# A decoder on one core: value tiles moved between two stages, query sums and LoRA splits reordered

## What was changed

Twelve value tiles move from the mix to the products, where 14 stand ahead of the transposes and 10 behind them; the square root stands between the ninth and the tenth eviction, and the sine between the nineteenth and the twentieth. The values are stored with the head innermost, and the mix keeps its scores in PSUM. In the queries, VectorE sums group u before it scales group u - 1, with two buffers of squares. In LoRA, the slot products move into routing's block, the splits of the weights into the slots' block, and the choice weights to the end of VectorE's stream there.

```diff
-SOLVE_TILES, ROUTED_TILES, PRODUCT_TILES = 30, (10, 6), 12
+SOLVE_TILES, ROUTED_TILES, PRODUCT_TILES = 30, (10, 6), 24
...
# feature_products
+    EARLY, NORM, SINE = 14, 9, 19
...
-            for x in range(PRODUCT_TILES):
+            for x in range(EARLY):
                 made.product(pe, x, 0)
...
                 last.then_inc(s.feat, 1)
+            for x in range(EARLY, PRODUCT_TILES):
+                made.product(pe, x, 0)
...
-            for x in range(PRODUCT_TILES):
+            for x in range(EARLY):
+                if x == NORM:
+                    act.wait_ge(s.ssqm, 1)
+                    nc.scalar.activation(norm[:], ssqm[:], ACT.Sqrt).then_inc(s.norm, 1)
                 made.evict(act, x, PRODUCT_TILES)
-            act.wait_ge(s.ssqm, 1)
-            nc.scalar.activation(norm[:], ssqm[:], ACT.Sqrt).then_inc(s.norm, 1)
...
-            act.wait_ge(s.ready, 2)
-            nc.scalar.activation(k.feat[:], near[:], ACT.Sin).then_inc(s.sined, 1)
+            for x in range(EARLY, PRODUCT_TILES):
+                if x == SINE:
+                    act.wait_ge(s.ready, 2)
+                    nc.scalar.activation(k.feat[:], near[:], ACT.Sin).then_inc(s.sined, 1)
+                made.evict(act, x, PRODUCT_TILES)
...
-                nc.vector.tensor_tensor(k.vals[:, p, :], ps[0:PT, p, QKH * AD:], brow[:, QKH * AD:], ALU.add)\
+                nc.vector.tensor_tensor(k.vals[:, p, :].rearrange("q (d h) -> q h d", d=AD),
+                                        ps[0:PT, p, QKH * AD:].rearrange("q (h d) -> q h d", d=AD),
+                                        brow[:, QKH * AD:].rearrange("q (h d) -> q h d", d=AD), ALU.add)\
                     .then_inc(s.biased, 1)
# feature_mix
-        score = sb(nc, ctx, "fm_score", [PT, 2, AH, AHKV])
+        score = ps[0:PT, 0:2, 0:AH * AHKV].rearrange("q s (h g) -> q s h g", h=AH)
...
-                                        k.vals[:, p, :].rearrange("q (h d) -> q d h", d=AD).unsqueeze(1)
+                                        k.vals[:, p, :].rearrange("q (d h) -> q d h", d=AD).unsqueeze(1)
# grouped_queries
-        sq = sb(nc, ctx, "gq_sq", [PT, 512])
+        sq = sb(nc, ctx, "gq_sq", [PT, 2, 512])
...
-                    if u >= 1:
-                        act.wait_ge(s.ssq, u)
-                    nc.scalar.square(sq[:], ps[0:PT, u % 4, :]).then_inc(s.squared, 1)
+                    if u >= 2:
+                        act.wait_ge(s.ssq, u - 1)
+                    nc.scalar.square(sq[:, u % 2], ps[0:PT, u % 4, :]).then_inc(s.squared, 1)
...
+            for u in range(QUADS + 1):
+                if u < QUADS:
+                    sums(u)
+                if u:
+                    scale(u - 1)
# route
             last.then_inc(s.product, 1)
+            if pe_work is not None:
+                pe_work(pe)
# routed_lora
+        weights = ((w1s, w1), (b1xs, b1x))
...
+        def tokens_high(act):
+            nc.scalar.copy(k.xs[:, 0], k.xnT[:]).then_inc(s.high, 1)
+
+        def tokens_low(pool):
+            nc.gpsimd.memset(z[:], 0.0).then_inc(s.zeroed, 1)
+            pool.wait_ge(s.high, 1)
+            nc.gpsimd.tensor_tensor(k.xs[:, 1], k.xnT[:], k.xs[:, 0], ALU.subtract).then_inc(s.low, 1)
...
+        def slot_products(pe):
+            pe.wait_ge(s.a1_in, 16)
+            for p in range(PAIRS):
+                for c in range(CC):
+                    last = nc.tensor.matmul(psv[:, p, :], k.xnT[:, c, p * PT:(p + 1) * PT], a1[:, c, :],
+                                            start=(c == 0), stop=(c == CC - 1))
+            last.then_inc(s.slot_product, 1)
...
+                  awaited=(s.loaded, 16 * (len(operands) - 1)), pool_work=tokens_low, act_work=tokens_high,
+                  pe_work=slot_products)
+            lora_slots(nc, k, psv, z, s.slot_product, weights_high, weights_low)
```

More of the change, by code:

```diff
@@ L1157, in route @@
 def route(nc, k, tag, norm_tag, weight, bias, experts=8, loads=(), awaited=None,
-          pool_work=None, act_work=None, keep=None):
+          pool_work=None, act_work=None, pe_work=None, keep=None):
     N = PAIRS * experts
@@ L1890, in _, with sums @@
                                            op0=ALU.mult, op1=ALU.mult).then_inc(s.weight, 1)
-            for u in range(QUADS):
+            def sums(u):
                 if u == QUADS // 2:
@@ L1897, in _ @@
                     dve.wait_ge(s.mean, u - 1)
-                nc.vector.tensor_reduce(ssq[:, u % 2, :], quad(sq[:]), AX.X, ALU.add).then_inc(s.ssq, 1)
+                nc.vector.tensor_reduce(ssq[:, u % 2, :], quad(sq[:, u % 2]), AX.X, ALU.add).then_inc(s.ssq, 1)
                 dve.wait_ge(s.ssq, u + 1)
@@ L1903, in _, with scale @@
                     .then_inc(s.mean, 1)
+            def scale(u):
                 dve.wait_ge(s.rms, u + 1)
@@ L2345, in grouped_attention, with lora_slots @@
         grouped_softmax(nc, k, t, pre)
-def lora_slots(nc, k, a1):
+def lora_slots(nc, k, psv, z, s_product, split_high, split_low):
     ER = E1 * R1
@@ L2353, in lora_slots @@
         chosen = sb(nc, ctx, "ls_chosen", [PT, 2, PAIRS, E1])
-        z = sb(nc, ctx, "ls_z", [PT, 2, PAIRS, 128])
-        ps = pb(nc, ctx, "ls_ps", 1)
         pt = pb(nc, ctx, "ls_pt", 4)
-        s = sems(nc, ctx, "ls", "product onehot chosen weight scaled zeroed masked turned copied low summed")
+        s = sems(nc, ctx, "ls", "onehot chosen weight scaled masked turned copied low summed")
         block = ctx.enter_context(nc.Block())
-        psv = ps[0:PT, 0, :].rearrange("q (p n) -> q p n", p=PAIRS)
         @block.gpsimd
         def _(pool):
-            nc.gpsimd.memset(z[:], 0.0).then_inc(s.zeroed, 1)
+            split_low(pool)
         @block.tensor
         def _(pe):
[L2367 to L2371, removed]
             for m in range(2):
@@ L2382, in _ @@
         def _(act):
+            split_high(act)
             for n in range(4):
@@ L2391, in _ @@
                 nc.vector.tensor_scalar(k.onehot[:, m], k.rank[:], float(m), None, ALU.is_equal).then_inc(s.onehot, 1)
[L2392 to L2401, removed]
+            dve.wait_ge(s.onehot, 2)
+            dve.wait_ge(s_product, 1)
             for m in range(2):
@@ L2415, in _ @@
                                         ALU.subtract).then_inc(s.low, 1)
+            for m in range(2):
+                nc.vector.tensor_tensor(chosen[:, m], k.onehot[:, m], k.prob[:], ALU.mult).then_inc(s.chosen, 1)
+                dve.wait_ge(s.chosen, m + 1)
+                nc.vector.tensor_reduce(k.wchoice[:, m, :], chosen[:, m], AX.X, ALU.add).then_inc(s.weight, 1)
+                nc.vector.tensor_scalar_mul(k.onehotw[:, m], chosen[:, m], LSCALE).then_inc(s.scaled, 1)
+            dve.wait_ge(s.weight, 2)
+            nc.vector.tensor_tensor(k.wsum[:], k.wchoice[:, 0, :], k.wchoice[:, 1, :], ALU.add).then_inc(s.summed, 1)
 def lora_mlp(nc, k, w1s, b1xs, b1, w2a2, b2x, b2):
@@ L2560, in routed_lora @@
         b2 = sb(nc, ctx, "rl_b2", [PT, HID])
-        s = sems(nc, ctx, "rl", "loaded high low")
+        s = sems(nc, ctx, "rl", "a1_in loaded slot_product zeroed high low")
         operands = ((a1, "l_a1"), (w1, "l_w1"), (b1x, "l_b1x"), (b1, "l_b1"), (w2a2, "l_w2a2"), (b2x, "l_b2x"),
                     (b2, "l_b2"))
[L2566 to L2571, removed]
+        weights = ((w1s, w1), (b1xs, b1x))
@@ L2572, in high_parts, with weights_high, weights_low @@
+        def tokens_high(act):
[4 more added lines that the diff above has]
+            nc.gpsimd.tensor_tensor(k.xs[:, 1], k.xnT[:], k.xs[:, 0], ALU.subtract).then_inc(s.low, 1)
+        def weights_high(act):
+            for parts, src in weights:
                 nc.scalar.copy(parts[:, 0], src[:]).then_inc(s.high, 1)
-        def low_parts(pool):
-            for n, (parts, src) in enumerate(to_split):
-                pool.wait_ge(s.high, n + 1)
+        def weights_low(pool):
+            for n, (parts, src) in enumerate(weights):
+                pool.wait_ge(s.high, n + 2)
@@ L2577, in low_parts @@
                 nc.gpsimd.tensor_tensor(parts[:, 1], src[:], parts[:, 0], ALU.subtract).then_inc(s.low, 1)
[L2578 to L2584, removed]
+            pool.wait_ge(s.low, 1 + len(weights))
+        def slot_products(pe):
[5 more added lines that the diff above has]
+            last.then_inc(s.slot_product, 1)
@@ new lines, in routed_lora @@
+        with ExitStack() as inner:
+            ps = pb(nc, inner, "ls_ps", 1)
+            psv = ps[0:PT, 0, :].rearrange("q (p n) -> q p n", p=PAIRS)
+            z = sb(nc, inner, "ls_z", [PT, 2, PAIRS, 128])
+            route(nc, k, "r1", "ln5", t["r1_w"], t["r1_b"],
+                  loads=[(dst[:], t[name], s.a1_in if name == "l_a1" else s.loaded) for dst, name in operands],
+                  awaited=(s.loaded, 16 * (len(operands) - 1)), pool_work=tokens_low, act_work=tokens_high,
+                  pe_work=slot_products)
+            lora_slots(nc, k, psv, z, s.slot_product, weights_high, weights_low)
```

## What the kernel has to compute

```python
# feature attention: 16 query heads, 8 key and value heads, head size 16
q, k = rotate(q), rotate(k)
feats = lambda x: concat([sin(x / norm(x) @ R.T), cos(x / norm(x) @ R.T)]) / 4
kv  = einsum('bhsf,bhsd->bsfd', feats(k), v)
out = einsum('bhsf,bsfd->bhsd', feats(q), kv) @ Wo.T + bo
# grouped attention over the context: queries normalised by head
q = rms_norm((h @ Wq).reshape(B, S, 16, 128), q_norm_w)
v = context @ Wv                        # 192 value tiles of 125 rows x 512
# routed LoRA: two of eight experts for each token
probs = softmax(x @ W_r.T + b_r); w_topk, idx_topk = top_k(probs, 2)
u1 = einsum('nd,erd->ner', x, A1)
h  = gelu(x @ W1.T + b1 + (u1 * onehot(idx)) @ B1 * 2)
```

## Where the time went without the edit

| | |
|---|---|
| median of three runs | 3324.22 us (3320.52 to 3329.36) |
| profiled execution | 3336.93 us, span 3334.9 us |
| granted TensorE clock, mean | 0.942 |
| PE busy | 2958.3 us (89%) |
| DVE busy | 1892.9 us (57%) |
| POOL busy | 1208.7 us (36%) |
| ACT busy | 1161.7 us (35%) |

### Profiler output for the unedited kernel

How to read it: one execution, slowest core, us unless ns; L and a number is a source line. 1 busy time by engine, 2 the same in 40 slices (tenths; PEclk the granted TensorE clock), 3 DMA queues, 4 the chain that set the end, 5 groups by cost and what they waited for, 6 DMA issues and landing times. The chain is left out here.

```text
span 3334.9 us, 44899 instructions
## 1 busy us (share of the span) xinstructions
PE 2958.3 (89%) x14908; PEld 2196.5 (66%) x14908; DVE 1892.9 (57%) x2952; ACT 1161.7 (35%) x1900; POOL 1208.7 (36%) x962
## 2 busy tenths in 40 slices
PE   6999999999999978779667769999999999999778
PEld 4557648655764845459333358888888888888665
DVE  5765875677587522311583546666666666665441
ACT  2232233223223311111122325555555555555330
POOL 1413323341432310033061355565656556564110
PEclk9999999999999989789778989999999999999979
DMA  1250052025006148477354222222212122221110
GB/s 42 70 149 8 14 168 52 21 77 142 8 14 180 39 162 336 164 274 266 112 148 133 89 80 83 63 78 63 72 62 78 62 63 84 63 78 48 36 39 11
DMA packets 256698, 311.13 MB, mean 93 GB/s; under 512 B 84560, under 2 KB 191008, under 8 KB 250672
## 3 DMA queue, kind: packets, MB, share of 16 engines
q1 hardware_dynamic: 210208, 195.04, 18.7%
q10 hardware_dynamic: 41472, 75.52, 6.7%
q0 software_dynamic: 4800, 37.63, 3.2%
HBM read 237.62 MB, written 73.29 MB: 93 GB/s over the span
## 5 line engine op out<-in xcount | busy, mean ns | idle before, releaser
L2248 POOL TENSOR_TENSOR gx_krms_sb<-gx_kmean_sb,minus_half_sb 125x4 f32<-125x4 f32 x192 | 193.9, 1010 | 440.5 <-DVE gx_kmean_sb L2295 440.5
L2116 PE MATMUL gx_ps_k<-ga_wk_sb,ga_piece_sb 128*125 128x512 f32 x1152 | 321.5, 417 | 7.6 <-PEq L1802 6.6
L2139 PE MATMUL gx_ps_s<-gx_khalf_sb,gx_qhalf_sb 128*112 128x500 f32 x1152 | 296.5, 402 | 28.1 <-issue 17.4
L2169 PE MATMUL gx_ps_o<-gx_pT_sb,gx_val_sb 125*128 125x224 f32 x1536 | 314.6, 355 | 0.1
L2309 DVE TENSOR_REDUCE gx_negmax_sb<-gx_ps_s 112x1 f32<-112x1500 f32 x128 | 220.2, 1720 | 151.4 <-PE gx_ps_s L2139 151.3
L2169 PEld LDWEIGHTS gx_ps_o<-gx_pT_sb,gx_val_sb 125*128 125x128 f32 x1536 | 280.7, 190 | 0.4 <-ACT gx_pT_sb L2195 0.3
L2139 PEld LDWEIGHTS gx_ps_s<-gx_khalf_sb,gx_qhalf_sb 128*112 128x112 f32 x1152 | 196.6, 177 | 81.3 <-issue 24.0
L2268 POOL TENSOR_TENSOR gx_khalf_sb<-gx_kT_sb,gx_khalf_sb 128x1500 fp32r<-128x1500 f32 x64 | 217.1, 3392 | 78.9 <-ACT gx_khalf_sb L2235 78.9
L2116 PEld LDWEIGHTS gx_ps_k<-ga_wk_sb,ga_piece_sb 128*125 128x125 f32 x1152 | 209.3, 191 | 47.4 <-issue 6.9
L2293 DVE TENSOR_REDUCE gx_kssq_sb<-gx_ksq_sb 125x4 f32<-125x512 f32 x192 | 131.6, 685 | 189.0 <-ACT gx_ksq_sb L2204 187.5
L2155 PEld LDWEIGHTS gx_ps_t<-ident_sb,gx_prob_sb 112*125 112x125 f32 x1536 | 203.8, 190 | 41.3 <-ACT gx_pT_sb L2195 22.8
(11 more groups left out here) (324 smaller groups left out, 5673.2 us busy)
## 6 DMA issues: line engine op xcount, KB each, us to landing
gx_val_sb<-values_hbm SPq DMA_DIRECT2D x64, 768.0 KB, 4.8
values_hbm<-gv_vstage_sb ACTq DMA_DIRECT2D x120, 256.0 KB, 2.1
ca_kv_sb<-c_ctx SPq DMA_DIRECT2D x16, 1536.0 KB, 10.7
ca_kvT_sb<-c_ctxT SPq DMA_DIRECT2D x16, 1500.0 KB, 14.5
ga_raw_sb<-x_ctxT SPq DMA_DIRECT2D x48, 500.0 KB, 5.4
gv_vraw_sb<-c_pieces ACTq DMA_DIRECT2D x60, 256.0 KB, 2.8
values_hbm<-fm_vstage_sb ACTq DMA_DIRECT2D x44, 256.0 KB, 2.4
scratch_q<-gq_qT_sb SPq DMA_DIRECT2D x8, 896.0 KB, 3.6
```

The lines of the kernel that those rows point to most:

```text
L2116: last = nc.tensor.matmul(ps_k[0:KT, tile % 2, :], piece[:, slot, a, c, lo:lo + KT], wk[:, b, c, :], start=((c, a, b) == terms[0]), stop=( ...
L2139: last = nc.tensor.matmul(ps_s[0:PT, b, 0:KS], qhalf[:, j, of_q, 2 * h:2 * h + 2, :], khalf[:, h // 2 % 2, of_k, b * KS:(b + 1) * KS], sta ...
L2169: last = nc.tensor.matmul(ps_o[:, 0, 0:2 * PT], val[0:KT, h // 2 % 2, x, :], pT[:, x], start=(x == 0), stop=(x == NKT - 1))
L2248: nc.gpsimd.tensor_tensor(krms[:, tile % 2], kmean[:, tile % 2], k.minus_half[0:KT, 0:4], ALU.pow)\
```

## A guess before measuring

Three stages run one after the other, each bounded by what ends it: TensorE's tiles in the mix, waits in queries and LoRA. Gains of 16 + 13 + 13 = 42 us gave 3282 us, range 3264 to 3302.

## On the chip

The edit saved 1.1% of the run time.

The changed kernel took 3290.81 us (median of four runs, 3288.37 to 3293.1) beside 3326.79 us for the kernel before: a ratio of 0.9892, 95% interval 0.987 to 0.9914, or 36.0 us less (29 to 43 by the interval). It was forecast at 3282 us, 3264 to 3302.

The account below looks back on a forecast made before the run.

Parts of the forecast that it names:

- TensorE ends the mix, and 12 tiles fewer leave it 60 us of 82: Feature attention's mix: TensorE's 44 value tiles set its end; twelve fewer take off 22.4 us, the mix counted 21 us shorter.
- The slow multiply of VectorE falls from 3.87 to 2.3 us: In the mix: with values contiguous and scores in PSUM, VectorE's multiply drops from 3.87 to about 2.3 us.
- GpSimd's 57 us of products run level with TensorE: In the mix: GpSimd's eight products of 7.09 us, 57 us, then run about level with TensorE's 60 us.
- The products stage ends 5 us later: Products: two more early tiles (3.7 us) fit a 7.5 us wait; ten late ones cost about 9 us; net 5 us more.
- The queries give 13 us: Queries: TensorE waited 16.4 us for VectorE, which sat through GpSimd's power; sums one step ahead hide most, 13 us.
- LoRA gives 13 us: LoRA: a 6.7 us wait for an exponential behind weight splits and 6.2 us of slot products leave the path; 13 us.
- Less contention in routing: LoRA's routing: less contention gives a little more, without a figure of its own, within LoRA's 13 us.
- What the splits beside the slots take back: LoRA's slots: weight splits running beside them take some of the gain back, without a figure, within LoRA's 13 us.
- The sum, 42 us: Whole kernel: 16 us from products with mix, 13 from the queries and 13 from LoRA, 42 us less.

## Afterwards

### Why the prediction was right in its sum and wrong in parts

The main cause of the shorter time is that feature attention's mix ends earlier: 12 of the 44 value tiles that kept TensorE busy beside it moved to the products, and VectorE's chain, which then ends the mix, was made shorter too, by the values stored with the head innermost and the scores kept in PSUM. With feature attention's part of the change alone the kernel took 3315.8 us, 22.3 us less than before (ratio 0.9934). These two layouts with all 44 tiles left in the mix gave nothing (ratio 1.001, mix 91.6 us); the tiles moved with the old layouts left the mix at 81.6 us; with both it takes 69.7 us. The reordered query sums alone gave 10.6 us, LoRA alone 11.3 us.

- **TensorE ends the mix, and 12 tiles fewer leave it 60 us of 82.** Right: 59.6 us. The mix, put at 21 us shorter, was 25.8 us shorter by the two traces and some 22 to 24 us against three more traces with all 44 tiles in it (91.6 with the layouts only, 92.0 and 93.6 with LoRA or the queries only, against 69.7).
- **The slow multiply of VectorE falls from 3.87 to 2.3 us.** Right, 2.29 us. It was put down to the strided read of the values and to sharing with GpSimd; the run with only the scores back in SBUF separates them: with the values contiguous the multiply stays at 2.29 us. Sharing held up one multiply of eight, the first (5.57 us in the kernel before, the others 3.62 to 3.64); the rest of the slowness was the strided read.
- **GpSimd's 57 us of products run level with TensorE.** This step failed. The products took 36.0 us, 4.51 us each: of the 7.09 us of before only some 4.5 were their own work, the rest was time held up behind VectorE's multiply. What ends the mix now is VectorE's chain and, behind it, the way of the mixed rows through DRAM, which the prediction did not count: 9.6 us from VectorE's last reduce to TensorE's transposes, 3.7 us of them a wait of TensorE.
- **The products stage ends 5 us later: two early tiles fill a wait, ten late ones cost 9 us.** Right, 5.6 us by the traces. The transposes began 3.9 us earlier in the stage (41.8 us after its first matmul instead of 45.7), and from the last matmul of the angles to the mix's first tile it took 9.1 us more (32.8 instead of 23.7). Not counted was TensorE's clock, which fell to 1.2 GHz during the transposes: in one run with the tiles moved, where it stayed at 2.4 GHz, the stage was 4.9 us shorter.
- **The queries give 13 us, because sums one step ahead hide GpSimd's power.** The right mechanism, over-sized: the kernel took 10.6 us less with this alone. The stretch shrank by 12.5 us between the two traces, but the three other traces with the new order have 84.6 to 85.0 us instead of 82.8, some 10.4 us less than the 95.3 of before. TensorE keeps 7.8 of its 16.4 us of waiting.
- **LoRA gives 13 us, as an exponential no longer waits behind splits of the weights and the slot products leave the path.** 11.8 us in the trace, 11.3 us with this alone. Of the 6.7 us that VectorE waited for the exponential, only 2.8 were the splits; 3.7 were the load of the weights, for which the splits themselves stood. The wait is now 0.3 us. Less contention in routing, put at "a little", was 4.8 us: two operations of VectorE took 3.02 and 2.73 us beside GpSimd's splits and take 0.22 and 0.69 now. What the splits beside the slots take back, left as "some", is one operation: VectorE's subtract of 112x512 took 4.45 us instead of 0.69, behind GpSimd's 4.51 us split of the weights, and TensorE waited 3.8 us for it.
- **The sum, 42 us.** The parts were put at 16, 13 and 13 us and gave 22.3, 10.6 and 11.3 us alone, 44.2 together: by these medians the first was put too low and the other two too high, and that the sum came so near them is in part luck. The whole gave 36.0 us with an interval of 29 to 43, and the forecast of 3282 us was 9 us low: 2.6 us of that is the base, 3324.2 us against a median of 3326.8 with a fourth run, and the rest the gain. The rows used came from an execution 10 us above the median, whose products and mix (178.0 us) were 3 to 5 us longer than in the three other traces that left the tiles in the mix (173.3 to 175.1 us). How the missing 6 us are shared between the stages is within the spread and stays open, as does what the layouts give in time once the tiles have moved: with the tiles moved and the old layouts the mix was 11.9 us longer, but the ratios, 0.9908 without the new layouts and 0.9892 with them, have intervals that overlap.

### What to carry to other kernels

Work put beside a stage as filler is free only as long as the stage's own chain is longer; find which of the two ends last, and move filler until they end together. A faster chain under longer filler gives nothing (1.001 here) until the filler is moved. And an operation of GpSimd that looks slow beside VectorE may be waiting for it: compare its shortest instance with its median (4.47 against 7.96 us for GpSimd's product in the kernel before) before taking the mean as its cost.

### What the runs showed of the hardware

**VectorE and GpSimd exclude each other in some operations.** With the mix's scores in SBUF, VectorE's multiply reads both operands from there. The timeline of the changed kernel with only the scores back in SBUF (start us, duration us), VectorE:

```profile
1710.31 4.24 DVE L1737 TENSOR_TENSOR fm_prod_sb<-fm_score_sb,fa_vals_sb 112x2048 f32<-112x2048 f32 x1
...
1719.10 2.29 DVE L1737 TENSOR_TENSOR fm_prod_sb<-fm_score_sb,fa_vals_sb 112x2048 f32<-112x2048 f32 x1
```

and GpSimd:

```profile
1719.14 6.61 POOL L1725 TENSOR_TENSOR fm_prod_sb<-fa_feat_sb 112x2048 f32<-112x2048 f32 x1 [0.23 <-DVE fm_score_sb L1734]
```

The product begins 0.04 us behind the multiply and takes 6.61 us, about the multiply's 2.29 us and the 4.47 us of the shortest product; the first multiply, which met a running product, took 4.24 us instead of 2.29. With one operand in PSUM both run at their own pace (2.29 and 4.51 us). The Trainium skill, "SBUF — State Buffer", section "SBUF: two separate sides", says that a VectorE operation with two SBUF inputs and a GpSimd operation that reads SBUF take a shared pair of ports as an exclusive lock, and that the one that starts second is blocked for the whole instruction. These rows agree, as does LoRA's subtract at 4.45 us.

**The strided read cost 0.65 ns an element.** In the changed kernel with both layouts of the mix put back (scores in SBUF, values strided), multiplies that started ahead of GpSimd's product took 3.63 us, against 2.29 us for contiguous values with the scores in SBUF too: 1.34 us over 2,048 elements read 64 bytes apart. The timeline of VectorE in that kernel:

```profile
1706.46 3.63 DVE L1735 TENSOR_TENSOR fm_prod_sb<-fm_score_sb,fa_vals_sb 112x2048 f32<-112x2048 f32 x1
```

The Trainium skill, "Vector Engine (DVE) Microarchitecture Reference", section "Measured stream behaviour on trn2", gives about 0.65 cycle an element for a port that hops to another region at every element, and more for small non-adjacent steps than for large ones; at the 0.96 GHz given there 0.65 cycle is 0.68 ns, an estimate. The measured 0.65 ns is close to that, and this small step of 64 bytes cost no more.

**The clock of the products' transposes fell in three traces and not in a fourth.** The same stream of TensorE ran mostly at 1.2 GHz there in the kernel after and at 2.4 GHz in the changed kernel with both layouts of the mix put back. TensorE's timeline of the kernel after:

```profile
1655.16 0.74 PE L1611 MATMUL fp_ps<-ident_sb,fp_rotn_sb 112*128 112x112 f32 x6
1658.28 0.80 PE L1622 MATMUL fp_ps<-fp_rdiag_sb,fp_rotT_sb 128*112 128x64 f32 x6 [2.38 <-ACT fp_rotT_sb L1641]
...
1661.33 0.77 PE L1611 MATMUL fp_ps<-ident_sb,fp_rotn_sb 112*128 112x112 f32 x3
```

and of the kernel with both layouts put back:

```profile
1651.57 0.74 PE L1611 MATMUL fp_ps<-ident_sb,fp_rotn_sb 112*128 112x112 f32 x6
1653.90 0.80 PE L1622 MATMUL fp_ps<-fp_rdiag_sb,fp_rotT_sb 128*112 128x64 f32 x6 [1.59 <-ACT fp_rotT_sb L1641]
...
1657.07 0.46 PE L1611 MATMUL fp_ps<-ident_sb,fp_rotn_sb 112*128 112x112 f32 x3
```

In the first, TensorE had waited 2.38 us for ScalarE's copy; three transposes then took 0.77 us from 1661.3 us on, and the granted clock from 1661.4 to 1669.4 us was 0.50, which is 1.2 GHz. In the second the wait was 1.59 us, three transposes took 0.46 us, and the clock stayed at 1.00. From the first transpose to the last start of a matmul for the angles that is 13.5 against 8.7 us (1655.2 to 1668.7 and 1651.6 to 1660.3), 4.8 of the 4.9 us by which the products of that run were shorter. Two more traces with the tiles moved side with the first: feature attention's part alone had a wait of 2.33 us there, the changed kernel with only the scores back in SBUF one of 2.49 us, and in both three transposes came to take 0.77 us. So three traces show the fall and one does not; that the wait, and not something else, decides it was not tried.
